# A DLRM tower on one core: other sample chunks in the top layer, and the orders of all engines rewritten for them

## Chip, cores, metric

One core of one Trainium2 chip. The metric is device time in microseconds (us). Times of kernels are medians of repeated executions; rows are of one profiled execution.

## What is computed

```python
e = stack([tbl_f[ids[:, f]] for f in range(50)], axis=1)      # 512 samples, 50 fields, 16 numbers each
z = einsum('bid,bjd->bij', e, e)[:, upper triangle]           # 1225 products of pairs for each sample
h = concatenate([z, dense_ctx], axis=1)                       # 1241 columns
h = maximum(h @ W_top1 + b_top1, 0)                           # 1241 -> 512
h = maximum(h @ W_top2 + b_top2, 0)                           # 512 -> 256
y = h @ W_top3                                                # 256 -> 1
```

Everything is float32.

## The kernel before, in words

**Two sources of embeddings.** The 23 fields with small tables are picked by one-hot matmuls in the first 44 us. The other 27 fields are gathered: GpSimd (POOL) issues 108 indirect DMAs (line 274), each for 128 rows of 16 numbers. Eight of them fill one block of `emb` (four the last, half block), and each block has its own semaphore `gathered[j]`.

**16 steps.** A step `k` is 32 samples and needs 108 gathered rows, so it ends inside some block (`pieces_of`): step 8 needs block 7, step 9 block 8, step 10 block 9, steps 11 and 12 block 10, step 13 block 11, step 14 block 12 and step 15 the half block 13. For each step:

- `turn_step(k)` (TensorE, PE, lines 355 to 361) transposes the gathered rows into the one PSUM tile `tr`. It waits for the gathers of the block.
- `place_left(k)` (ScalarE, ACT, line 550) copies `tr` to `xt`.
- `lay_out(k)` (ACT, line 558) and `spread(k)` (VectorE, DVE, line 665) lay `xt` out block-diagonally in `bd`, which has two buffers. `lower(k)` splits the eight copies of a step between them: six on DVE for k in `EARLY`, otherwise five.
- `multiply(k)` (PE, lines 452 to 463) makes the products of pairs in `gram`; ACT (line 597) and DVE (line 741) copy a half each to `z`.

**The top layer, in chunks of steps.** `CHUNKS` lists the steps of each chunk; a chunk is 32 samples times its steps. For a chunk `c`:

- `top1(c, start, stop)` (PE, lines 384 to 398) multiplies `z` by `W_top1` over K1 = 13 blocks of rows. A chunk in `SPLIT` has 128 samples and goes as three one-pass products (`z_lo` by `w1_hi`, `z_hi` by `w1_lo`, `z_hi` by `w1_hi`), after `split_z(c)` (ACT line 576, DVE line 721) and `split_w1` (ACT line 534, DVE line 631) have made the parts. Any other chunk goes as float32, and chunks of 64 or 32 samples put two or four of the 13 blocks side by side in the columns of the array (`ways`); the thirteenth is shared out (line 384).
- `copy_h1(c)` (ACT line 566 or DVE line 674) copies the result, `turn(c)` (PE, line 407) transposes it, and `relu_h1(c)` (DVE, lines 686 and 689) adds up the ways and applies the maximum.
- `top2(i)` (PE, line 421) is the second layer of a group of chunks (`GROUPED`), `last(i)` (DVE, lines 700 and 705) its maximum and the product with `W_top3`, `turn_y(i)` (PE, line 430) and `lay_y` (DVE, line 713) make a row of it, and one DMA stores that row (line 306).

**The order is written by hand.** Each engine runs its instructions strictly in the order of the program. PE, ACT and DVE each walk k = 0 to 15, with two lists: `middle[k]` is run before PE's `multiply(k)` (on ACT and DVE before the copy of step k's products), `after[k]` behind it. On PE the walk is

```python
for k in range(STEPS):
    if k and k not in EARLY:
        turn_step(k)
    if k + 1 in EARLY:
        turn_step(k + 1)
    # middle[k], then multiply(k), then after[k]
```

So a step's `turn_step` stands behind all of the `after` list of the step ahead of it. A stage in a list can wait (for a copy, for `z`), and everything behind it on the engine then waits too.

Of the kernel before, what the change touches and what calls it, by code (L numbers as in the profile page):

```python
# [24 lines left out]
P = 128  # L25
# [31 lines left out]
    return [(j, at - j * P) for j in range(at // P, (at + STEP_ROWS - 1) // P + 1)]  # L57


EARLY = [*range(1, 8), 12]  # L60
H1, H2 = 512, 256
MS = H1 // P
K1 = 13
# [8 lines left out]
LAST_OWN = {0: (0, 1, 2), 1: (3, 4, 5), 2: (6, 7, 8), 3: (9,)}  # L72


CHUNKS = [range(0, 2), range(2, 6), range(6, 10), range(10, 14), range(14, 15), range(15, 16)]
GROUPED = [[0], [1], [2], [3], [4, 5]]
SPLIT = [2, 3]
PIECES = [slice(0, 2), slice(2, 7), slice(7, K1)]
Z_PIECES = [slice(0, 32), slice(32, 80), slice(80, P)]

# [1 line left out]
def lower(k):  # L82

    return 6 if k in EARLY else 5

# [57 lines left out]
def build(nc, table, idx, picked_ids, tabs_in, const_in, rest_in, w1_in, w2_in, b2_in,  # L143
# [4 lines left out]
    with ExitStack() as ctx:  # L148
# [66 lines left out]

        h1_of = [h1p] * (len(CHUNKS) - 1) + [gram[:, STEPS % 2, 0, :]]
        h2_of = [h2p] * (len(GROUPED) - 1) + [gram[:, STEPS % 2, 1, 0:H2]]
# [27 lines left out]
        def turned_at(i):  # L245

            n = samples(*GROUPED[i])
            at = 256 + (P if i == len(GROUPED) - 1 else 0)
            return h2p[0:1, at:at + n]

        def samples(*chunks):
            return sum(len(CHUNKS[c]) for c in chunks) * PER_STEP

# [56 lines left out]
        def _(pe):  # L310
# [35 lines left out]
            def turn_step(k):  # L346

                if k:
                    pe.wait_ge(xt_ready, k)
                parts = pieces_of(k)  # L350
                for j, at in parts:
                    pe.wait_ge(gathered[j], 16 * (GROUPS if j < FULL else GROUPS // 2))
                    chosen = const[:, C_ID + at:C_ID + at + STEP_ROWS]
                    if j < FULL:
                        mm = nc.tensor.matmul(tr[:, 0:STEP_ROWS], emb[:, j, :], chosen,  # L355
                                              start=j == parts[0][0], stop=j == parts[-1][0])
                        continue
                    low = const[0:HALF, C_ID + at:C_ID + at + STEP_ROWS]
                    high = const[HALF:P, C_ID + at + HALF:C_ID + at + HALF + STEP_ROWS]
                    nc.tensor.matmul(tr[0:HALF, 0:STEP_ROWS], emb[0:HALF, j, 0:HALF], low, start=False, stop=True)  # L360
                    mm = nc.tensor.matmul(tr[HALF:P, 0:STEP_ROWS], emb[HALF:P, j, 0:HALF], high, start=False, stop=True)
                mm.then_inc(turned, 1)

            def top1(c, start=0, stop=K1):


                n = samples(c)
                at = CHUNKS[c][0] * PER_STEP
                ways = P // n
                if start == 0:  # L370
                    pe.wait_ge(z_a, CHUNKS[c][-1] + 1)
                    pe.wait_ge(z_b, CHUNKS[c][-1] + 1)
                    if 0 < c < len(CHUNKS) - 1:
                        pe.wait_ge(h1_copied, c)
# [3 lines left out]
                for k in range(start, stop):  # L378
                    if c not in SPLIT:
                        spare = ways > 1 and K1 % ways == 1  # L380
# [10 lines left out]
                    if k == 0:  # L391
                        pe.wait_ge(z_lo_ready, len(Z_PIECES) * (SPLIT.index(c) + 1))
                    for part in PIECES:
                        if k == part.start and c == SPLIT[0]:
                            pe.wait_ge(w1_lo_ready, part.stop)
# [30 lines left out]
            def turn_y(i):  # L426

                pe.wait_ge(y_ready, i + 1)
                n = samples(*GROUPED[i])
                nc.tensor.matmul(turned_at(i), y[0:n, i:i + 1], const[0:n, C_ID:C_ID + n],  # L430
                                 start=True, stop=True).then_inc(y_turned, 1)
# [35 lines left out]
            for g in range(PICKED):  # L467
                pick_rows(g)
                if g % PER == 1 and g > PER:
# [1 line left out]
            turn_step(0)  # L471
            add_up(len(BATCHES) - 1)

            middle = {8: [(top1, 1, 4, 7)], 9: [(top1, 1, 10, 12)], 10: [(top1, 2, 0, 3)], 11: [(top1, 2, 5, 8)],
                      13: [(top1, 2, 12), (turn, 2)], 14: [(top1, 3, 4, 8)], 15: [(start_with_bias,), (turn, 3), (top1, 4, 0, 4)]}
            after = {2: [(top1, 0, 0, 4)], 3: [(top1, 0, 4, 8)], 4: [(top1, 0, 8)], 5: [(turn, 0)],
                     6: [(top1, 1, 0, 4)], 7: [(top2, 0)], 8: [(top1, 1, 7, 10)],
                     9: [(turn_y, 0), (top1, 1, 12), (turn, 1)],
                     10: [(top2, 1), (top1, 2, 3, 5)], 11: [(top1, 2, 8, 9)], 12: [(turn_y, 1), (top1, 2, 9, 12)],
                     13: [(top2, 2), (top1, 3, 0, 4)], 14: [(turn_y, 2), (top1, 3, 8)],  # L480
                     15: [(top1, 4, 4), (top1, 5, 0, 4), (turn, 4), (top1, 5, 4), (top2, 3, 0, 1), (turn, 5),
                          (top2, 3, 1), (top2, 4), (turn_y, 3), (turn_y, 4)]}
            for k in range(STEPS):
                if k and k not in EARLY:
                    turn_step(k)
                if k + 1 in EARLY:
                    turn_step(k + 1)
# [7 lines left out]
        def _(act):  # L495
# [50 lines left out]
            def place_left(k):  # L546

                act.wait_ge(turned, k + 1)
                src = tr[:, 0:STEP_ROWS].rearrange("p (b f) -> p b f", f=GATHERED)
                nc.scalar.copy(xt[:, k, :, PICKED:FIELDS], src).then_inc(xt_ready, 1)  # L550

            def lay_out(k):

                if k >= NBD:
                    act.wait_ge(gram_ready, k - NBD + 1)
                act.wait_ge(xt_ready, k + 1)
                for o in range(lower(k), GROUPS):
                    cp = nc.scalar.mul(bd[:, k % NBD, o, :, :], xt[:, k, :, 0:FIELDS],  # L558
                                       const[:, C_MASK + o:C_MASK + o + 1])
                cp.then_inc(bd_high, 1)  # L560
# [8 lines left out]
            def split_z(c):  # L569
                at = CHUNKS[c][0] * PER_STEP  # L570
                if c > SPLIT[0]:
                    act.wait_ge(h1_ready, c)
                act.wait_ge(z_b, CHUNKS[c][-1] + 1)
                act.wait_ge(z_a, CHUNKS[c][-1] + 1)
                for part in Z_PIECES:
                    nc.scalar.copy(z_hi[:, part, :], z[:, at + part.start:at + part.stop, :]).then_inc(z_hi_ready, 1)

            middle = {3: [(split_w1, 0)], 4: [(split_w1, 1)], 5: [(split_w1, 2)], 6: [(split_w1, 3, 4)],
                      7: [(split_w1, 5, 6)], 8: [(split_w1, 7, 8, 9)], 9: [(split_w1, 10, 11, 12)]}
            after = {4: [(copy_h1, 0)], 9: [(copy_h1, 1), (split_z, 2)], 13: [(split_z, 3)], 15: [(copy_h1, 4), (copy_h1, 5)]}  # L580
            place_left(0)
            for t in range(len(BATCHES)):
                if PER * (t + 1) + 4 >= PICKED:
# [3 lines left out]
            for k in range(STEPS):  # L587
                if k and k not in EARLY:
                    place_left(k)
                    lay_out(k)  # L590
                if k + 1 in EARLY:
                    place_left(k + 1)
# [9 lines left out]
        def _(dve):  # L602
# [56 lines left out]
            def spread(k):  # L659

                dve.wait_ge(xt_ready, k + 1)
                if k >= NBD:
                    dve.wait_ge(gram_ready, k - NBD + 1)
                for o in range(lower(k)):
                    cp = nc.vector.tensor_scalar(bd[:, k % NBD, o, :, :], xt[:, k, :, 0:FIELDS],  # L665
                                                 const[:, C_MASK + o:C_MASK + o + 1], None, ALU.mult)
                cp.then_inc(bd_low, 1)
# [47 lines left out]
            def split_z(c):  # L715
                if c > SPLIT[0]:
                    dve.wait_ge(h1_ready, c)
                at = CHUNKS[c][0] * PER_STEP
                for i, part in enumerate(Z_PIECES):
                    dve.wait_ge(z_hi_ready, len(Z_PIECES) * SPLIT.index(c) + i + 1)  # L720
                    nc.vector.tensor_tensor(z_lo[:, part, :], z[:, at + part.start:at + part.stop, :],  # L721
                                            z_hi[:, part, :].bitcast(fp32), ALU.subtract).then_inc(z_lo_ready, 1)

            middle = {10: [(relu_h1, 1)], 13: [(relu_h1, 2)], 14: [(last, 2)], 15: [(relu_h1, 3)]}
            after = {3: [(split_w1, 0)], 4: [(split_w1, 1)], 5: [(relu_h1, 0), (split_w1, 2)],
                     6: [(split_w1, 3, 4)], 7: [(last, 0), (split_w1, 5, 6)], 8: [(split_w1, 7, 8, 9)],
                     9: [(split_z, 2), (split_w1, 10, 11, 12)], 10: [(lay_y, 0), (last, 1)], 12: [(lay_y, 1), (copy_h1, 2)],
                     13: [(split_z, 3)], 14: [(lay_y, 2), (copy_h1, 3)],
                     15: [(relu_h1, 4), (relu_h1, 5), (last, 3), (last, 4), (lay_y, 3, 4)]}
            spread(0)  # L730
            for k in range(STEPS):
                if k and k not in EARLY:
                    spread(k)
# [69 lines left out]
```

## Time and profile before

| | |
|---|---|
| median of 3 runs | 170.87 us (170.06 to 171.35) |
| the profiled execution's own time | 170.61 us |
| its span | 168.8 us |
| mean granted TensorE clock | 0.909 |
| PE busy | 126.8 us (75%) |
| POOL busy | 109.0 us (65%) |
| DVE busy | 81.8 us (48%) |
| ACT busy | 54.7 us (32%) |

The span runs from the first to the last instruction that the profile shows; the execution's own time is 1.8 us longer. Times of rows are us from the start of the span. A granted clock of 1.00 is 2.4 GHz, 0.50 is 1.2 GHz. Matmuls overlap in the rows, so the pace of a run of them is read from their starts. A float32 matmul appears as two records, a one-pass matmul as one.

### The profile page before, as it was taken

What the parts mean: (1) busy time and instruction counts of PE and PEld (TensorE: products, weight loads), DVE (VectorE), ACT (ScalarE), POOL (GpSimd) and SP (SyncE); (2) the same over time, 40 slices, a digit from 0 to 9 for tenths busy, and PEclk for the clock granted to TensorE, in tenths of its full rate; (3) what the DMA queues carried; (4) which work ended last, traced back from release to release, by engine and by line L of the source; (5) the groups of instructions that cost most, each with busy time, mean ns of one, the idle gap of its engine ahead of it and who ended that gap; (6) DMA issues with size and microseconds to landing.
All of it is one profiled execution on the core that took longest, in us unless ns stands there. A gap on an engine that the chain in (4) does not pass through costs nothing.

```text
span 168.8 us, 3770 instructions
## 1 busy us (share of the span) xinstructions
PE 126.8 (75%) x1556; PEld 88.3 (52%) x1556; DVE 81.8 (48%) x203; ACT 54.7 (32%) x121; POOL 109.0 (65%) x112
## 2 busy tenths in 40 slices
PE   0018699998579092694999919578799698999994
PEld 0015337656366060644566715367698488996452
DVE  2048999897474050437607503491261541416233
ACT  3226545522643040433606007530150340304110
POOL 2787877777777777777777777777777777200000
PEclk9999759999999958589699996969999969999999
DMA  6499979940000000000010000000000000000000
GB/s 136 125 343 363 398 223 440 395 107 8 6 13 12 6 8 6 10 12 6 6 12 4 10 8 6 6 6 11 6 12 8 6 10 7 4 4 0 4 0 0
DMA packets 7186, 11.59 MB, mean 69 GB/s; under 512 B 2465, under 2 KB 5121, under 8 KB 6914
## 3 DMA queue, kind: packets, MB, share of 16 engines
q1 hardware_dynamic: 3282, 9.59, 15.6%
q0 software_dynamic: 3456, 0.89, 5.2%
q10 hardware_dynamic: 432, 0.87, 1.8%
q8 instruction: 12, 0.20, 0.5%
q14 instruction: 4, 0.03, 0.1%
HBM read 11.32 MB, written 0.03 MB: 67 GB/s over the span
## 4 chain that ended last, share of the span: by engine, by line
POOL 57%; issue 18%; PE 17%; DVE 3%; DMA 3%; ACT 1%; DVEq 0%; ACTq 0%
POOL emb L274 57%; PE h1p L396 3%; PE h1p L397 2%; PE h1p L398 2%; PE h1p L388 2%; PE gram L388 2%; PE gram L452 2%; DMA emb<-in_table,rows 1%; DMA ids<-in_idx 1%; DVE z_lo L721 1%; PE gram L421 1%; PE h1tp L407 1%; DVE bd L665 1%; PE h2p L421 1%; PE tr L355 1%
## 5 line engine op out<-in xcount | busy, mean ns | idle before, releaser
L274 POOL DMA_INDIRECT emb<-in_table,rows x108 | 108.8, 1007 | 35.7 <-issue 32.6
L665 DVE TENSOR_SCALAR bd<-xt,const 128x200 f32<-128x200 f32 x88 | 23.3, 331 | 34.2 <-ACT xt L550 31.9
L355 PE MATMUL tr<-const,emb 128*128 128x108 f32 x56 | 12.5, 316 | 19.8 <-DMA emb<-in_table,rows 19.3
L388 PE MATMUL h1p<-w,z 128*128 128x512 f32 (+2 forms) x74 | 26.8, 711 | 0.0
L326 PE MATMUL gram<-onehot,hi 128*128 128x512 f32 x23 | 12.1, 524 | 14.2 <-DVE onehot L649 13.1
L355 PEld LDWEIGHTS tr<-const,emb 128*128 128x128 f32 x56 | 9.3, 203 | 25.5 <-DMA emb<-in_table,rows 21.0
L550 ACT COPY xt<-tr 128x108 f32<-128x108 f32 x16 | 4.0, 251 | 55.3 <-PE tr L355 50.3
L452 PE MATMUL gram<-bd,xt 128*32 128x80 f32 x512 | 18.4, 253 | 2.3 <-DVE bd L665 2.3
L624 DVE SCALAR_TENSOR_TENSOR masked<-z,const,gram 128x512 f32<-128x512 uint8 x23 | 16.8, 739 | 2.7 <-PE gram L326 2.7
L452 PEld LDWEIGHTS gram<-bd,xt 128*32 128x32 f32 x512 | 13.2, 118 | 7.3 <-DVE bd L665 3.6
L558 ACT ACTIVATE bd<-xt,const 128x200 f32<-128x200 f32 x40 | 15.9, 453 | 1.4
L457 PE MATMUL gram<-bd,xt 128*32 128x24 f32 (+1 forms) x512 | 16.2, 195 | 0.0
L326 PEld LDWEIGHTS gram<-onehot,hi 128*128 128x128 f32 x23 | 5.2, 228 | 20.4 <-issue 14.5
L457 PEld LDWEIGHTS gram<-bd,xt 128*32 128x32 f32 x512 | 15.8, 120 | 0.0
L388 PEld LDWEIGHTS h1p<-w,z 128*128 128x128 f32 (+2 forms) x74 | 11.7, 236 | 7.1 <-issue 5.7
L741 DVE COPY z<-gram 128x208 f32<-128x208 f32 x16 | 5.9, 369 | 18.2 <-PE gram L463 18.1
L396 PE MATMUL h1p<-w_hi,z_lo 128*128 128x512 f32 x26 | 13.2, 508 | 0.7 <-DVE z_lo L721 0.7
L397 PE MATMUL h1p<-w_lo,z_hi 128*128 128x512 f32 x26 | 11.3, 435 | 0.0
L398 PE MATMUL h1p<-w_hi,z_hi 128*128 128x512 f32 x26 | 11.2, 432 | 0.0
L597 ACT COPY z<-gram 128x208 f32<-128x208 f32 x16 | 5.2, 327 | 16.6 <-PE gram L463 16.5
L326 PE MATMUL gram<-onehot,lo 128*128 128x512 f32 x23 | 10.5, 456 | 0.0
L396 PEld LDWEIGHTS h1p<-w_hi,z_lo 128*128 128x128 f32 x26 | 9.0, 345 | 1.5 <-issue 1.0
(73 smaller groups left out, 168.8 us busy)
## 6 DMA issues: line engine op xcount, KB each, us to landing
z<-scratch SPq DMA_DIRECT2D x3, 768.0 KB, 6.6
emb<-in_table,rows POOLq DMA_INDIRECT x108, 2.3
w<-in_w SPq DMA_DIRECT2D x1, 1536.0 KB, 10.1
w<-in_w SPq DMA_DIRECT2D x1, 1280.0 KB, 6.9
w<-in_w SPq DMA_DIRECT2D x2, 512.0 KB, 3.9
w<-in_tabs SPq DMA_DIRECT2D x1, 896.0 KB, 6.7
w<-in_tabs SPq DMA_DIRECT2D x1, 832.0 KB, 8.2
z<-scratch SPq DMA_DIRECT2D x1, 640.0 KB, 10.7
```

Of the source, the lines that this page charges most:

```text
L274: pool.indirect_dma_start(out=emb[:, k, o * DIM:(o + 1) * DIM], out_offset=None, in_=table[:, :], in_offset=bass.IndirectOffsetOnAxis(ap=r ...
L326: mm = nc.tensor.matmul(pick[:, g % 4, :], part[:, at, :], moving, start=i == 0, stop=i == len(terms) - 1)
L355: mm = nc.tensor.matmul(tr[:, 0:STEP_ROWS], emb[:, j, :], chosen, start=j == parts[0][0], stop=j == parts[-1][0])
L388: mm = nc.tensor.matmul(h1_of[c][n * w:n * (w + 1), :], z[:, at:at + n, k], w1[:, k, :], start=k < ways, stop=k + ways >= K1 - spare)
L396: nc.tensor.matmul(h1p[:, :], z_lo[:, :, k], w1_hi[:, k, :], start=k == 0, stop=False)
L397: nc.tensor.matmul(h1p[:, :], z_hi[:, :, k], w1_lo[:, k, :], start=False, stop=False)
L398: mm = nc.tensor.matmul(h1p[:, :], z_hi[:, :, k], w1_hi[:, k, :], start=False, stop=k == K1 - 1)
L452: nc.tensor.matmul(pairs_at(k, b, QUAD * t)[:, :, 0:SET], xt[:, k, b, SET * t:SET * t + QUAD], moving[:, :, SET * t:SET * (t + 1)], start= ...
L457: nc.tensor.matmul(pairs_at(k, b, QUAD * q)[:, :, SET:SET + n], xt[:, k, b, SET * t:SET * t + QUAD], moving[:, :, SET * t + c:SET * t + c ...
L558: cp = nc.scalar.mul(bd[:, k % NBD, o, :, :], xt[:, k, :, 0:FIELDS], const[:, C_MASK + o:C_MASK + o + 1])
L624: nc.vector.scalar_tensor_tensor(out=masked[:, g % NMK, :], in0=qh[:, 1, g, :], scalar=const[:, C_H:C_H + 1], in1=pick[:, g % 4, :], op0=A ...
L665: cp = nc.vector.tensor_scalar(bd[:, k % NBD, o, :, :], xt[:, k, :, 0:FIELDS], const[:, C_MASK + o:C_MASK + o + 1], None, ALU.mult)
```

## The change

Chunks before: 64, 128, 128, 128, 32 and 32 samples, the third and fourth of them split. Chunks after: 128, 128, 128, 64, 32 and 32, the second and third split. `EARLY` shrinks from steps 1 to 7 and 12 to steps 1 to 4, so steps 5 to 7 and 12 are turned at their own place, and have five of the eight copies on DVE. The lists of PE, ACT and DVE are new;  No DMA and no gather is changed, nor the number of steps. `turned_at` places the last group's row behind the one ahead of it.

```diff
-EARLY = [*range(1, 8), 12]
+EARLY = range(1, 5)
-CHUNKS = [range(0, 2), range(2, 6), range(6, 10), range(10, 14), range(14, 15), range(15, 16)]
+CHUNKS = [range(0, 4), range(4, 8), range(8, 12), range(12, 14), range(14, 15), range(15, 16)]
 GROUPED = [[0], [1], [2], [3], [4, 5]]
-SPLIT = [2, 3]
+SPLIT = [1, 2]
 # turned_at
-            at = 256 + (P if i == len(GROUPED) - 1 else 0)
+            at = 256 + (samples(*GROUPED[i - 1]) if i == len(GROUPED) - 1 else 0)
 # PE
-            middle = {8: [(top1, 1, 4, 7)], 9: [(top1, 1, 10, 12)], 10: [(top1, 2, 0, 3)], 11: [(top1, 2, 5, 8)],
-                      13: [(top1, 2, 12), (turn, 2)], 14: [(top1, 3, 4, 8)], 15: [(start_with_bias,), (turn, 3), (top1, 4, 0, 4)]}
-            after = {2: [(top1, 0, 0, 4)], 3: [(top1, 0, 4, 8)], 4: [(top1, 0, 8)], 5: [(turn, 0)],
-                     6: [(top1, 1, 0, 4)], 7: [(top2, 0)], 8: [(top1, 1, 7, 10)],
-                     9: [(turn_y, 0), (top1, 1, 12), (turn, 1)],
-                     10: [(top2, 1), (top1, 2, 3, 5)], 11: [(top1, 2, 8, 9)], 12: [(turn_y, 1), (top1, 2, 9, 12)],
-                     13: [(top2, 2), (top1, 3, 0, 4)], 14: [(turn_y, 2), (top1, 3, 8)],
-                     15: [(top1, 4, 4), (top1, 5, 0, 4), (turn, 4), (top1, 5, 4), (top2, 3, 0, 1), (turn, 5),
-                          (top2, 3, 1), (top2, 4), (turn_y, 3), (turn_y, 4)]}
+            middle = {7: [(turn, 0)], 11: [(turn, 1)], 13: [(top1, 2, 12)], 14: [(top1, 3, 10)]}
+            after = {3: [(top1, 0, 0, 2)], 4: [(top1, 0, 2, 6)], 5: [(top1, 0, 6, 12)], 6: [(top1, 0, 12)],
+                     7: [(top2, 0)], 8: [(top1, 1, 0, 6)], 9: [(turn_y, 0), (top1, 1, 6, 12)], 10: [(top1, 1, 12)],
+                     11: [(top2, 1), (top1, 2, 0, 4)], 12: [(turn_y, 1), (top1, 2, 4, 12)],
+                     13: [(turn, 2), (top1, 3, 0, 6), (top2, 2), (top1, 3, 6, 10)],
+                     14: [(turn_y, 2), (turn, 3), (top1, 4), (start_with_bias,), (top2, 3), (turn, 4)],
+                     15: [(top1, 5), (turn_y, 3), (turn, 5), (top2, 4), (turn_y, 4)]}
 # ACT
-            middle = {3: [(split_w1, 0)], 4: [(split_w1, 1)], 5: [(split_w1, 2)], 6: [(split_w1, 3, 4)],
-                      7: [(split_w1, 5, 6)], 8: [(split_w1, 7, 8, 9)], 9: [(split_w1, 10, 11, 12)]}
-            after = {4: [(copy_h1, 0)], 9: [(copy_h1, 1), (split_z, 2)], 13: [(split_z, 3)], 15: [(copy_h1, 4), (copy_h1, 5)]}
+            middle = {3: [(split_w1, 0)], 4: [(split_w1, 1, 2)], 5: [(split_w1, 3, 4, 5)], 6: [(split_w1, 6, 7, 8)],
+                      7: [(split_w1, 9, 10, 11, 12)]}
+            after = {6: [(copy_h1, 0)], 7: [(split_z, 1)], 10: [(copy_h1, 1)], 11: [(split_z, 2)], 14: [(copy_h1, 4)],
+                     15: [(copy_h1, 5)]}
 # DVE
-            middle = {10: [(relu_h1, 1)], 13: [(relu_h1, 2)], 14: [(last, 2)], 15: [(relu_h1, 3)]}
-            after = {3: [(split_w1, 0)], 4: [(split_w1, 1)], 5: [(relu_h1, 0), (split_w1, 2)],
-                     6: [(split_w1, 3, 4)], 7: [(last, 0), (split_w1, 5, 6)], 8: [(split_w1, 7, 8, 9)],
-                     9: [(split_z, 2), (split_w1, 10, 11, 12)], 10: [(lay_y, 0), (last, 1)], 12: [(lay_y, 1), (copy_h1, 2)],
-                     13: [(split_z, 3)], 14: [(lay_y, 2), (copy_h1, 3)],
-                     15: [(relu_h1, 4), (relu_h1, 5), (last, 3), (last, 4), (lay_y, 3, 4)]}
+            middle = {7: [(relu_h1, 0)], 11: [(relu_h1, 1)], 13: [(copy_h1, 2)], 14: [(last, 2)]}
+            after = {3: [(split_w1, 0)], 4: [(split_w1, 1, 2)], 5: [(split_w1, 3, 4, 5)], 6: [(split_w1, 6, 7, 8)],
+                     7: [(split_w1, 9, 10, 11, 12), (split_z, 1)], 8: [(last, 0)], 10: [(lay_y, 0)],
+                     11: [(split_z, 2), (last, 1)], 12: [(lay_y, 1)], 13: [(relu_h1, 2)],
+                     14: [(copy_h1, 3), (lay_y, 2), (relu_h1, 3), (last, 3), (relu_h1, 4)],
+                     15: [(relu_h1, 5), (last, 4), (lay_y, 3, 4)]}
```

## Rows read from the trace of the kernel before

**Rows 1.** The page's chain of work that ended last, shares of the span.

```profile
POOL 57%; issue 18%; PE 17%; DVE 3%; DMA 3%; ACT 1%; DVEq 0%; ACTq 0%
```

**Rows 2.** Timeline of POOL: last gather of block 10, and of half block 13.

```profile
118.85 0.94 POOL L274 DMA_INDIRECT emb<-in_table,rows  x1 [0.30 <-issue]
...
143.94 0.94 POOL L274 DMA_INDIRECT emb<-in_table,rows  x1 [0.30 <-issue]
```

**Rows 3.** Timeline of PE: `turn_step` of 11, of 15, the bias matmul.

```profile
121.20 0.47 PE L355 MATMUL tr<-const,emb 128*128 128x108 f32 x2 [0.64 <-DMA emb<-in_table,rows]
...
152.17 0.36 PE L355 MATMUL tr<-const,emb 128*128 128x108 f32 x2
...
152.79 0.64 PE L439 MATMUL gram<-b,ones 1*64 1x256 f32 x2
```

**Rows 4.** Windows: stretch, length, busy time of PE and others, clock, DMA.

```profile
121.20:152.20 31.00, 28.53 (x364) 25.68 (x365) 11.37 (x35) 8.31 (x22) 18.05 (x19) 0.94 0.06 7
```

**Rows 5.** Timeline of all engines: one step's ACT copy, DVE copies, products, `z`.

```profile
121.71 0.25 ACT L550 COPY xt<-tr 128x108 f32<-128x108 f32 x1 [5.54 <-PE tr L355]
...
124.86 0.35 PE L452 MATMUL gram<-bd,xt 128*32 128x80 f32 x8
...
126.05 0.37 DVE L741 COPY z<-gram 128x208 f32<-128x208 f32 x1 [1.17 <-PE gram L463]
...
144.12 1.31 DVE L665 TENSOR_SCALAR bd<-xt,const 128x200 f32<-128x200 f32 x5 [4.33 <-ACT xt L550]
```

**Rows 6.** Timeline of PE: split `top1`, then 64 samples, then 32 samples.

```profile
129.26 0.42 PE L396 MATMUL h1p<-w_hi,z_lo 128*128 128x512 f32 x1
...
130.02 0.42 PE L396 MATMUL h1p<-w_hi,z_lo 128*128 128x512 f32 x1
...
51.78 1.15 PE L388 MATMUL h1p<-w,z 128*64 128x512 f32 x4
...
54.15 0.47 PE L355 MATMUL tr<-const,emb 128*128 128x108 f32 x2
...
157.69 1.11 PE L388 MATMUL gram<-w,z 128*32 128x512 f32 x8
...
161.44 0.70 PE L421 MATMUL h2p<-w,h1t 128*128 128x256 f32 x2
```

**Rows 7.** Timeline of ACT and DVE: the splitting of `z` for one chunk.

```profile
107.52 1.77 ACT L576 CAST z_hi<-z 128x416 fp32r<-128x416 f32 x3
...
108.10 2.14 DVE L721 TENSOR_TENSOR z_lo<-z,z_hi 128x416 fp32r<-128x416 f32 x3 [2.08 <-ACT z_hi L576]
```

**Rows 8.** Timeline of DVE and PE: copy, transposes and maximum of a chunk, second layer.

```profile
132.69 0.69 DVE L674 COPY h<-h1p 128x512 f32<-128x512 f32 x1 [3.68 <-PE h1p L398]
...
133.43 0.66 PE L407 MATMUL h1tp<-const,h 128*128 128x128 f32 x4 [0.79 <-DVE h L674]
...
159.43 0.69 DVE L686 TENSOR_REDUCE h1s<-h1tp 128x128 f32<-128x512 f32 x1 [3.04 <-PE h1tp L407]
...
164.09 1.94 PE L421 MATMUL gram<-w,h1t 128*64 128x256 f32 x8
...
166.07 0.42 DVE L705 SCALAR_TENSOR_TENSOR h2w<-gram,w 64x256 f32<-64x256 f32 x1 [0.98 <-PE gram L421]
...
166.86 0.35 DVE L713 COPY emb<-h2p 1x192 f32<-1x192 f32 x1 [0.36 <-PE h2p L430]
```

**Rows 9.** Windows of PE alone: stretch, length, busy, granted clock, DMA.

```profile
110.96:114.10 3.14, 3.14 (x8) 0.50 0.07 5
...
132.50:134.60 2.10, 0.80 (x5) 1.00 0.08 8
134.60:138.20 3.60, 3.55 (x72) 0.53 0.09 11
```

**Rows 10.** Timeline of DVE and POOL: a gather beside DVE's splitting of `w1`.

```profile
89.40 1.28 DVE L631 TENSOR_TENSOR w_lo<-w,w_hi 128x512 fp32r<-128x512 f32 x2
...
90.25 2.18 POOL L274 DMA_INDIRECT emb<-in_table,rows  x1 [0.30 <-issue]
```

## The prediction, made before the changed kernel was run

> **What bounds the kernel now.** I read the chain of waits first. It gives POOL more than half of the span and PE less than a fifth [rows 1]: POOL issues one gather after the other, and the chain moves to PE only near the end. The timeline of POOL shows the last gather of block 10 at 118.9 and of half block 13 at 143.9 [rows 2]. A gather can be used 2.35 us after its start: PE's turn of step 11, which waited for block 10, begins at 121.2 [rows 3]. Twenty gathers lie between the two starts, 1.25 us each, so a block of eight takes ten us. The data of steps 11 and 12 are there at 121.2, of step 13 at 131.2, of step 14 at about 141.2 and of step 15 at 143.9 + 2.35 = 146.3. But PE turns step 15 only at 152.2 [rows 3], six us late, and from 121.2 to 152.2 it is busy for 28.5 of 31 us [rows 4]. So behind 121.2 PE, with what its order makes it wait for, sets the end; the data do so no more. From 121.2 to the end are 47.6 us, from step 15's turn to the end 16.6.
>
> The question is then: how much PE work lies behind 121.2 in the new order, what waits stand in it, and how long is the tail behind step 15's turn.
>
> **Prices.** *A step.* From the start of `turn_step` to the copy in `xt` 0.75 us (121.20 to 121.96), then five DVE copies, 1.31: from turn to `multiply` 2.15 with nothing in between. `multiply` takes PE 1.1 us (124.86 to where the next stage starts), and the DVE half of `z` is ready 1.55 after its start (126.42) [rows 3, 5]. *A split chunk.* Three products take 0.76 us (129.26 to 130.02), 13 of them 10.0 [rows 6]. *64 samples in float32.* Four blocks and the shared thirteenth took 2.37 us (51.78 to 54.15) [rows 6]; the remaining eight go in pairs, and I take 0.86 a pair, from the 32-sample form below, so 5.8 in all. *32 samples.* From 157.69 to 161.44 are 3.75 us, with four transposes (0.6) inside, so 3.1 for a chunk; that is three rounds of 0.86 and the thirteenth [rows 6]. *Splitting z.* From the start on ACT to the end on DVE 2.7 us [rows 7]. *The rest of a chunk.* Copy 0.7, four transposes 0.6, DVE's sum and maximum 0.95, second layer 1.9 (its 64-wide form), the bias 0.6, and from the end of the last second layer to the end of the span 168.8 - (164.09 + 1.94) = 2.75 [rows 3, 8].
>
> **Before step 11.** Gathers are not touched and every step up to 10 waits for them. Chunk 0 ends after step 6, chunk 1 after step 10; the top layer between gathers 8, 9 and 10 is at most six split blocks, 4.6 us (7.7 at the low clock) plus 4 for the step, in gaps of ten. So PE is idle again when block 10 lands: block 9 lands ten us ahead at 111, step 10 and one block of `top1` take 4.8 at most, and nothing is to do from 115.8. Chunk 0 in float32 and the smaller `EARLY` are hidden here and I price them at nothing; were the cover gone, each us that PE came late to 121.2 would be a us at the end. The splits of `w1` and of `z` for chunk 1 lie between 69 and 93, before their readers. What is lost is the clock: the stretch behind the wait for block 9 ran at 0.50 [rows 9], and here PE idles 5.4 us ahead of block 10.
>
> **From 121.2 on, by the order of the lists** (us from the span's start):
>
> - Step 11: turned 121.2 and `turn(1)` done by 123; products at 123.6 at the low clock, `z` at 126.0. Chunk 2 is now steps 8 to 11, so all its 10 us come after this. It needs its split: 126.05 + 2.7 = 128.8. `top2(1)` lies beside that. Four blocks, 3.1: 131.9.
> - Step 12: its data came with step 11's, but its turn stands behind those blocks: 131.9. It is not in `EARLY` any more, and `middle[12]` is empty, so PE idles until the copies of `bd` are done: products at 134.1 to 135.2. Then `turn_y(1)` and eight blocks: 141.6.
> - Step 13: turned 141.6, ten us after its data. One block, products at 143.9 to 145.0, `z` at 145.4; `copy_h1(2)` and `turn(2)` beside it. First half of chunk 3, 3.2: 148.7. `top2(2)` 1.9: 150.6. Two pairs 1.7: 152.3.
> - Step 14: turned 152.3, eleven us late. One pair, then products at 154.5 to 155.6. DVE has `last(2)`, then `z` at 156.0, then `copy_h1(3)` until 156.7. `turn(3)` queues for that copy, and `top1(4)`, the bias, `top2(3)`, `turn(4)` and `turn_step(15)` queue behind `turn(3)`: 157.3, 160.4, 161.0, 162.9, 163.5.
> - Step 15: turned at 163.5, 17 us after its data, where it was 152.2 before. On DVE `last(3)` (from 162.9) and `relu_h1(4)` stand ahead of `spread(15)`, so `bd` is ready at 163.8 + 0.95 + 1.3 = 166.1; products to 167.2, `z` 167.7. Now nothing is left to lie beside anything: `top1(5)` 170.8, copy 171.4, `turn(5)` 172.0, DVE 172.95, `top2(4)` 174.9, end 177.7.
>
> That is 8.9 us over the 168.8 of before, with full clock from 128 on. Where it comes from: PE work between 121.2 and the end is nearly the same (about 2 us more, since chunk 2 is wholly there and `top2(1)` too, against a chunk 3 that costs 5.8 in place of 10). The remaining seven are waits: 1.7 ahead of `multiply(12)`, 0.9 each ahead of 11, 13 and 14, 1.1 for `copy_h1(3)`, 2.0 ahead of `multiply(15)`, and the last chunk's chain, which had chunk 4 and `top2(3)` beside it before.
>
> **The clock.** The trace shows what such waits do: PE was busy for 0.8 of the 2.1 us to 134.6, and the 3.6 us behind ran at 0.53, with products and a second layer in them [rows 9]. One such drop costs half of its stretch, 1.8 us. The new order has five places of this kind (from 132, 143, 154, 164, 171). None would be 177.7; all at 1.8 would add 9, but a drop that meets a wait costs less, and the 31 us from 121.2 had a mean clock of 0.94 with waits of this kind in them [rows 4]. I take one: 177.7 + 1.8 = 179.5 of span. With the 1.8 around the span the time is 181.3. The profiled execution had 170.6 against a median of 170.9, so I leave it there: **181.3 us**, 6% slower.
>
> **A rule on the gathers.** Next to DVE's splitting of `w1` and the copies behind it one gather took 2.18 us in place of 0.94 [rows 10]. The new order packs splits, `z_lo` and `spread(8)` into one stretch from 87 to 93, and takes others out of 93 to 111. From the one row a long gather costs 1.24; block 10 would land between 1.2 earlier and 1.2 later, and the end moves with it. The Trainium skill (SBUF — State Buffer, "Who interferes with whom") says that a VectorE operation in a two-port mode holds the port pair that it shares with GpSimd for the whole instruction, and GpSimd, which writes the descriptors of these gathers, is shut out. By that rule denser DVE work speaks for the later end; the trace bears it out by that one row, while the two gathers of rows 2 took 0.94.
>
> **Rivals.**
>
> 1. *The waits cost no clock*, and some are shorter than I add them: 177.7 + 1.8 = 179.5, with two waits of about one us gone 177.5. For it: outside that one drop the 31 us of rows 4 kept the clock (half of 3.6 us lost in 31 is 0.94). Chance 0.25.
> 2. *The clock drops in three or more places*, the last chunk's chain among them: 179.5 + 3 x 1.8 = 184.9. For it: the tail behind 163 has PE idle for about 4 of 11 us. Against: drops need not meet PE work. Chance 0.18.
> 3. *Gathers late* by the port, one long one ahead of 121.2: 181.3 + 1.2 = 182.5. Chance 0.05.
> 4. *Not slower: PE takes no wait behind 121.2.* The place is `turn_step(15)`. The work ahead of it is turns of steps 11 to 14 (2.0), four `multiply` (4.4), `top1` 10.0 + 5.8 + 3.1, `top2` three times (5.7), four `turn` (2.4), the bias and two `turn_y` (1.0): 34.4. Without a wait it would come at 155.6, and with the tail of 14.2 behind it (163.5 to 177.7) end at 169.8, so 171.6: no change. It gets faster from the point where that turn starts before 154.6. For it: float32 chunk 3 is cheaper than the split one was, and the shape of the rounds may hide a copy. Against: each wait above is a data dependence that no work in the lists covers. Chance 0.04, and 0.03 more for a time under 169.2, if I have mispriced chunk 3 or the data overlap by more than I see.
>
> The forecast with about one drop has the rest, 0.45.
>
> **How the numbers follow.** A measurement of this kernel can tell about 1% from no change. Slower by over 1%: 0.93. Within 1%: 0.04. Faster by over 1%: 0.03. The range reaches down to the first rival with the gathers 1.2 earlier (177.5 - 1.2 = 176.3) and up to the second (184.9): 176.3 to 185.
>
> **What would show it.** In the new profile `turn_step(12)` starts at about 132, of 13 at 142, of 14 at 152 and of 15 at 163.5 without a wait for a gather; PE waits for `bd` ahead of `multiply(12)` and `multiply(15)` for 1.7 to 2 us; DVE runs `last(3)`, `relu_h1(4)`, `spread(15)` back to back; from step 15's turn to the end are 14 us or more. The last gather stays at about 144. It is wrong if step 15 is turned before 155, if chunk 3's 64 samples take under 4 us or over 8, or if PE is still at work on chunk 1 when block 10 lands, which would be slower still.

## The result, and the profile after

The changed kernel takes 181.35 us (median; 179.92 to 182.05) against 170.8 in the runs that were taken beside it: ratio 1.061, 95% interval 1.053 to 1.069. Its profiled execution took 181.27 us with a span of 179.5. So it is slower by 6%, as forecast (181.3). All ratios compare fast runs alone, those within 1.5% of the fastest run of their kernel.

The chain of waits of the changed kernel, shares by engine:

```profile
POOL 49%; PE 22%; issue 16%; DVE 7%; DMA 3%; ACT 1%; DVEq 0%; ACTq 0%
```

The gathers' share of the chain shrank from [rows 1]. Before, the chain stayed on POOL up to the last gather of block 11 and reached PE with step 13's turn (two pieces of the chain, before):

```profile
128.84 2.39 DMA emb<-in_table,rows
...
131.28 0.47 PE tr L355 x2
```

In the changed kernel it leaves POOL one block earlier, at the last gather of block 10, and runs over PE and DVE from there:

```profile
118.49 2.27 DMA emb<-in_table,rows
```

So in the kernel before the data of step 13 still counted, until 131; in the changed kernel nothing behind block 10 does. The last gather is where it was [rows 2]:

```profile
118.49 0.94 POOL L274 DMA_INDIRECT emb<-in_table,rows  x1 [0.30 <-issue]
...
143.73 0.95 POOL L274 DMA_INDIRECT emb<-in_table,rows  x1 [0.30 <-issue]
```

Next PE's timeline behind block 10. It answers to [rows 3] and shows `turn_step` (L355) of steps 11 to 15, the products of 11, 12 and 15 (L452), and the start of chunk 2's `top1` (L396) and of chunk 5's (L388):

```profile
120.81 0.76 PE L355 MATMUL tr<-const,emb 128*128 128x108 f32 x2 [3.96 <-DMA emb<-in_table,rows]
...
123.22 0.50 PE L452 MATMUL gram<-bd,xt 128*32 128x80 f32 x8 [0.80 <-DVE bd L664]
...
128.50 0.61 PE L396 MATMUL h1p<-w_hi,z_lo 128*128 128x512 f32 x1 [0.60 <-DVE z_lo L720]
...
131.77 0.37 PE L355 MATMUL tr<-const,emb 128*128 128x108 f32 x2
133.81 0.34 PE L452 MATMUL gram<-bd,xt 128*32 128x80 f32 x8 [1.67 <-DVE bd L664]
...
141.35 0.59 PE L355 MATMUL tr<-const,emb 128*128 128x108 f32 x4
...
152.41 0.69 PE L355 MATMUL tr<-const,emb 128*128 128x108 f32 x4
...
157.00 0.66 PE L407 MATMUL h1tp<-const,h 128*128 128x128 f32 x4 [0.96 <-DVE h L673]
...
163.50 0.37 PE L355 MATMUL tr<-const,emb 128*128 128x108 f32 x2
...
166.07 0.35 PE L452 MATMUL gram<-bd,xt 128*32 128x80 f32 x8 [1.87 <-DVE bd L664]
...
167.77 1.95 PE L388 MATMUL gram<-w,z 128*32 128x512 f32 x8 [0.56 <-DVE z L740]
...
173.14 0.66 PE L407 MATMUL h1tp<-const,h 128*128 128x128 f32 x4 [0.50 <-ACT h L564]
174.84 1.94 PE L421 MATMUL gram<-w,h1t 128*64 128x256 f32 x8 [1.04 <-DVE h1t L688]
```

Only the first `turn_step` waits for a gather. The other four have no bracket: their data lay ready, and PE was not there. Step 15 is turned at 163.5, about 17 us after its last gather landed. From there the bracketed waits follow one another. PE's waits from 121 to the end, before first, after second (waited for, us in total, times, longest):

```profile
PE h1tp L407 <- DVE h L674: 0.8, 1, 0.8
PE h1p L396 <- DVE z_lo L721: 0.7, 1, 0.7
PE tr L355 <- DMA emb<-in_table,rows: 0.6, 1, 0.6
PE gram L452 <- DVE bd L665: 0.6, 1, 0.6
PE tr L355 <- ACT xt L550: 0.3, 1, 0.3
PE h2p L430 <- DVE h2w L705: 0.2, 1, 0.2
```

```profile
PE gram L452 <- DVE bd L664: 5.7, 5, 1.9
PE tr L355 <- DMA emb<-in_table,rows: 4.0, 1, 4.0
PE gram L421 <- DVE h1t L688: 1.0, 1, 1.0
PE h1tp L407 <- DVE h L673: 1.0, 1, 1.0
PE h1p L396 <- DVE z_lo L720: 0.6, 1, 0.6
PE gram L388 <- DVE z L740: 0.6, 1, 0.6
PE h2p L430 <- DVE h2w L704: 0.5, 1, 0.5
PE h1tp L407 <- ACT h L564: 0.5, 1, 0.5
```

Without the wait for block 10 itself these are 2.6 us before and 9.9 after. Behind step 15's turn PE waited 0.2 us before, for the last row of `y`, and 4.5 us after. The windows answer to [rows 4, 9]; columns as there, PE and others, then clock:

```profile
121.20:152.20 31.00, 27.19 (x301) 22.04 (x300) 9.90 (x28) 7.03 (x18) 18.00 (x19) 0.91 0.07 7
...
163.50:167.70 4.20, 1.84 (x76) 1.41 (x74) 2.83 (x11) 1.75 (x5) 0.00 (x0) 1.00 0.02 4
167.70:170.00 2.30, 2.23 (x20) 1.01 (x24) 0.00 (x0) 0.00 (x0) 0.00 (x0) 0.51 0.00 0
170.00:172.40 2.40, 2.40 (x21) 0.53 (x14) 0.00 (x0) 0.00 (x0) 0.00 (x0) 0.76 0.00 0
```

Behind 4.2 us in which PE was busy for 1.84, the clock fell to the lower level just as the last chunk's `top1` began.

### The profile page after: what moved, and what is told of

It is laid out like the page before. It is cut to its first block, busy times and chain, and to the rows that moved or that the text cites. A ratio compares the mean times of both kernels' runs of the same rounds, so it can differ in the third digit from the quotient of the medians.

```text
span 179.5 us, 3770 instructions
## 1 busy us (share of the span) xinstructions
PE 128.8 (72%) x1556; PEld 90.9 (51%) x1556; DVE 80.3 (45%) x199; ACT 56.3 (31%) x125; POOL 108.7 (61%) x112
## 4 chain that ended last, share of the span: by engine, by line
POOL 49%; PE 22%; issue 16%; DVE 7%; DMA 3%; ACT 1%; DVEq 0%; ACTq 0%
POOL emb L274 49%; PE h1p L388 4%; DVE bd L664 3%; PE gram L452 3%; PE gram L388 2%; PE h2p L421 2%; PE h1p L396 2%; PE h1p L397 2%; PE h1p L398 2%; DMA emb<-in_table,rows 1%; DMA ids<-in_idx 1%; PE tr L355 1%; DVE z_lo L720 1%; PE gram L421 1%; PE h1tp L407 1%
## 5 line engine op out<-in xcount | busy, mean ns | idle before, releaser
L664 DVE TENSOR_SCALAR bd<-xt,const 128x200 f32<-128x200 f32 x84 | 21.8, 326 | 52.6 <-ACT xt L548 50.4
L452 PE MATMUL gram<-bd,xt 128*32 128x80 f32 x512 | 19.2, 261 | 18.1 <-DVE bd L664 18.1
L452 PEld LDWEIGHTS gram<-bd,xt 128*32 128x32 f32 x512 | 13.7, 122 | 23.2 <-DVE bd L664 21.4
L388 PE MATMUL h1p<-w,z 128*128 128x512 f32 (+2 forms) x74 | 24.5, 655 | 0.5 <-ACT z L596 0.5
L355 PE MATMUL tr<-const,emb 128*128 128x108 f32 x56 | 11.4, 310 | 12.1 <-DMA emb<-in_table,rows 12.0
L355 PEld LDWEIGHTS tr<-const,emb 128*128 128x128 f32 x56 | 9.8, 214 | 16.5 <-DMA emb<-in_table,rows 13.0
L556 ACT ACTIVATE bd<-xt,const 128x200 f32<-128x200 f32 x44 | 17.3, 453 | 1.4
L457 PE MATMUL gram<-bd,xt 128*32 128x24 f32 (+1 forms) x512 | 16.6, 198 | 0.0
L457 PEld LDWEIGHTS gram<-bd,xt 128*32 128x32 f32 x512 | 16.4, 126 | 0.0
L388 PEld LDWEIGHTS h1p<-w,z 128*128 128x128 f32 (+2 forms) x74 | 11.4, 233 | 5.5 <-issue 3.0
L396 PE MATMUL h1p<-w_hi,z_lo 128*128 128x512 f32 x26 | 13.0, 501 | 0.6 <-DVE z_lo L720 0.6
L396 PEld LDWEIGHTS h1p<-w_hi,z_lo 128*128 128x128 f32 x26 | 9.0, 347 | 1.5 <-issue 1.0
```

The lines of the kernel that those rows point to most:

```text
L388: mm = nc.tensor.matmul(h1_of[c][n * w:n * (w + 1), :], z[:, at:at + n, k], w1[:, k, :], start=k < ways, stop=k + ways >= K1 - spare)
L396: nc.tensor.matmul(h1p[:, :], z_lo[:, :, k], w1_hi[:, k, :], start=k == 0, stop=False)
L452: nc.tensor.matmul(pairs_at(k, b, QUAD * t)[:, :, 0:SET], xt[:, k, b, SET * t:SET * t + QUAD], moving[:, :, SET * t:SET * (t + 1)], start= ...
L457: nc.tensor.matmul(pairs_at(k, b, QUAD * q)[:, :, SET:SET + n], xt[:, k, b, SET * t:SET * t + QUAD], moving[:, :, SET * t + c:SET * t + c ...
```

## The experiments

Two theories stood against each other. *Order:* each wait and each stage in PE's queue behind block 10 is on the path, the placing of steps 15 and 12 above all. *Chunks:* the other chunk sizes carry the loss and the order hardly matters. Ratios are to the kernel before, in runs on the same chip.

**e1: the new tail order alone, on the chunks of before**

```diff
-  after[14] = (turn_y, 2), (top1, 3, 8)
-  middle[15] = (start_with_bias,), (turn, 3), (top1, 4, 0, 4)
-  after[15] = (top1, 4, 4), (top1, 5, 0, 4), (turn, 4), (top1, 5, 4), (top2, 3, 0, 1), (turn, 5), (top2, 3, 1), (top2, 4), ...
+  after[14] = (turn_y, 2), (top1, 3, 8), (turn, 3), (top1, 4), (start_with_bias,), (top2, 3), (turn, 4)
+  after[15] = (top1, 5), (turn_y, 3), (turn, 5), (top2, 4), (turn_y, 4)
```

ACT's and DVE's lists for steps 14 and 15 go with it.

> The chunks of before, with only the end of the lists put into the new order: turn(3), top1(4), the bias, top2(3) and turn(4) between multiply(14) and turn_step(15), and DVE's last(3) and relu_h1(4) ahead of spread(15). Theory (the order around step 15 costs by itself): step 15's turn moves from 152.2 to about 160 and 14.3 us follow, so the span is 174 to 176 in place of 168.8, 5 to 7 us slower. Rival (the chunk sizes carry the loss, the order of the tail only rearranges PE work): within 1.5 us of before.

Measured: 175.92 us, ratio 1.029 (1.022 to 1.035), span 175.3. PE's timeline shows step 15's turn, its products and the last chunk:

```profile
159.07 0.37 PE L355 MATMUL tr<-const,emb 128*128 128x108 f32 x2
...
161.82 0.35 PE L452 MATMUL gram<-bd,xt 128*32 128x80 f32 x8 [2.04 <-DVE bd L664]
...
163.51 1.95 PE L388 MATMUL gram<-w,z 128*32 128x512 f32 x8 [0.56 <-DVE z L740]
```

The same two waits and the same slow start of the last chunk as in the changed kernel, with the old chunks. The tail order alone costs 2.9%, about 5 us of the 10.5.

**e2: step 12 back in `EARLY`**

```diff
-EARLY = range(1, 5)
+EARLY = [*range(1, 5), 12]
```

> The changed kernel with step 12 put back into EARLY. Theory (each wait behind 121.2 is on the path): the 1.7 us that PE waits for bd ahead of multiply(12) and the 0.4 us of its turn go, and 0.3 come back through the later z of step 11: span 179.5 - 1.7 = 177.8, about 1% faster than the changed kernel, 4.2 to 5% slower than before. Rival (the wait is taken back by a later one): the same 6% slower as the changed kernel.

Measured: 178.87 us, ratio 1.049 (1.044 to 1.055), span 176.3. The wait ahead of step 12's products is gone, and step 15 is turned at 162.0, 1.5 us earlier than in the changed kernel. The other 1.7 us of its span are the clock: in this execution it did not fall in the last chunk, whose `top1` took 3.0 us and not 4.6, although PE had waited just as long before it. The intervals of e2 and of the changed kernel (from 1.053) overlap a little, so the times leave the size of this gain open; its place is shown by the turn.

**e3: step 15 turned straight behind `multiply(14)`**

```diff
-  after[14] = (turn_y, 2), (turn, 3), (top1, 4), (start_with_bias,), (top2, 3), (turn, 4)
-  after[15] = (top1, 5), (turn_y, 3), (turn, 5), (top2, 4), (turn_y, 4)
+  after[14] = (turn_y, 2)
+  middle[15] = (turn, 3), (top1, 4), (start_with_bias,)
+  after[15] = (top2, 3), (turn, 4), (top1, 5), (turn_y, 3), (turn, 5), (top2, 4), (turn_y, 4)
```

On DVE `last(3)` and `relu_h1(4)` go behind step 15, and `relu_h1(3)` and, on ACT, `copy_h1(4)` go to `middle[15]`.

> The changed kernel with step 15 turned straight behind multiply(14), its products ahead of top2(3) and turn(4), and DVE's last(3) and relu_h1(4) behind spread(15). Theory: the 1.9 us ahead of multiply(15), the 0.6 us for its z and the low clock behind them go, and the turn lies in the wait for copy_h1(3): span 179.5 - 4.8 = 174.7, that is 3.5% slower than before. If the clock drop comes all the same, 176.3. Rival (chunk sizes): at most 1 us gained.

Measured: 177.2 us, ratio 1.040 (1.033 to 1.047), span 174.5. No wait for `bd` or `z` of step 15 is left, and the last chunk runs from 164.47. So about 4 us of the loss in the median are this placing of step 15, with the order on DVE that goes with it. The span fell by 5.0; 1.6 of that is the clock, which stayed at 1.00 in the last chunk's `top1` here (3.0 us in place of 4.6).

**e4: both edits**

> The changed kernel with both edits: step 12 in EARLY and step 15 turned straight behind multiply(14). Theory (the waits add up along PE's queue): their gains add: span 174.5 - 1.7 = 172.8, ratio to before 1.024 to 1.030; what is left over before, some 4 us, is the PE work that chunk 2 (steps 8 to 11) puts behind the gathers of block 10. Rival (chunk sizes are harmless and the order alone was to blame): within 1% of before.

Measured: 175.41 us, ratio 1.029 (1.022 to 1.036), span 173.6. The order alone was not all to blame: 2.9% are left with both placings mended. The ratio is in the range expected for gains that add, and the median is 1.8 us below e3's. The two profiled executions differ by 0.9 us of span only: block 10's turn is at 121.3 against 120.65 in e3, and the stretch at the low clock behind it came later and ran into chunk 2's products. A window of e4 (PE alone: stretch, length, busy, clock, DMA):

```profile
128.40:131.60 3.20, 3.20 (x12) 0.77 0.07 13
```

In the changed kernel and in e3 chunk 2's products had the full clock from 128.5 on. From step 15's turn (154.9) to the end are 18.7 us here, 16.6 before: what stays there is a last chunk with nothing beside its copy, its maximum and its last row, 2.0 us of waits:

```profile
PE gram L421 <- DVE h1t L688: 1.0, 1, 1.0
PE h2p L430 <- DVE h2w L704: 0.5, 1, 0.5
PE h1tp L407 <- ACT h L565: 0.5, 1, 0.5
```

The rest, 154.9 against 152.2 [rows 3], lies between the turns of step 11 and of step 15. Windows of PE alone over that stretch, before first, then e4:

```profile
121.20:152.17 30.97, 28.50 (x364) 0.94 0.06 7
```

```profile
121.31:154.88 33.57, 31.13 (x379) 0.90 0.06 6
```

PE is busy for 2.6 us more and waits as long as before. By the mean clocks about half of the 2.6 is time at the low clock and half is more work; that is an estimate from these two lines.

**e9: e4 with four of chunk 2's 13 blocks left out**

```diff
                 for k in range(start, stop):
+                    if c == 2 and 1 <= k <= 4:
+                        continue
```

> The kernel with both edits (step 12 early, step 15 turned at once), and blocks 1 to 4 of the 13 of chunk 2's first layer left out, so twelve products of 0.256 us less behind the gathers of block 10. Theory (what is left over before is PE work of chunk 2 queued ahead of all later steps): all 3.1 us come off: 173.6 - 3.1 = 170.5 of span, ratio 1.005 to 1.015. Rival (the data of steps 13 to 15 or DVE's queue set the end there): 1 us or less comes off.

Measured: 172.36 us, ratio 1.013 (1.008 to 1.018), span 170.6: 3.0 us less than e4 for 3.1 us of products. The first step turned behind the missing blocks shows no wait for gathers, nor does any later one. So chunk 2's work, which the new chunk sizes put wholly behind block 10 (before, five of its blocks lay ahead), is on the path one to one, and the data of steps 13 to 15 still are not.

**e10: more PE work ahead of block 10**

```diff
-                     10: [(top1, 1, 12)],
+                     10: [(top1, 1, 12), (fill, 26, 11)],
```

`fill` transposes a constant into the free tile `tr`; nobody reads it.

> The changed kernel with 26 transposes of a constant into the free tile tr behind chunk 1's last top1, so that PE works for some 3.5 us more while it waits for block 10. Theory (work ahead of block 10 is covered, and its wait costs only the clock behind it): not slower; the clock from 121 to 124 is 1.00, step 11's products take 1.1 us in place of 1.9, and z of step 11, its split and all behind it come 1.0 us earlier: ratio about 1.055. Rival (PE work ahead of block 10 is on the path, chunk 1 in step 8 to 10 too): 3 us slower, 1.08.

Measured: 180.3 us, ratio 1.059 (1.054 to 1.065), span 178.2. The 26 transposes took 3.9 us (115.5 to 119.4) and cost nothing, so what lies ahead of block 10 is covered. Windows of this kernel (stretch, length, PE busy, clock, DMA):

```profile
117.00:121.00 4.00, 3.39 (x27) 0.91 0.11 7
121.00:124.50 3.50, 2.24 (x75) 1.00 0.09 11
124.50:127.50 3.00, 1.43 (x7) 1.00 0.14 8
```

In the changed kernel a window over the same place shows the lower clock:

```profile
120.80:127.00 6.20, 5.40 (x79) 0.52 0.07 7
```

Chunk 2 starts at 127.2 in place of 128.5; 0.4 of that is an earlier gather, 0.9 the clock. It pays only that much since a wait for `z_lo` ends the stretch. The median gained 1.0 us, which the intervals don't tell from nothing.

**e6: PE kept busy while it waits for step 15's `bd`**

```diff
+FILL = 7
...
+                if k == STEPS - 1:
+                    pe.wait_ge(xt_ready, STEPS)
+                    for _ in range(FILL):
+                        nc.tensor.transpose(tr[:, 0:P], const[:, C_ID:C_ID + P], const[:, C_ID:C_ID + P])
                 multiply(k)
```

> The changed kernel with seven transposes of a constant into the free tile tr while PE waits for bd of step 15; their result is read by nobody. Clock theory: PE's idle time ahead of multiply(15) is what lets the granted clock fall in the last chunk's top1; with the fill it stays at 1.00 there and top1(5) takes 3.1 us in place of 4.6: span 177.9, ratio 1.045 to 1.055. Rival (the clock falls at any rate, or falls in some executions only, whatever PE does in this wait): no change from 1.06, and the clock of 167 to 171 below 0.8 again.

Measured: 179.87 us, ratio 1.058 (1.050 to 1.066), a little above the range expected; span 178.2. The clock stayed up (window of e6: PE and others, then the clock):

```profile
168.00:170.00 2.00, 1.82 (x24) 1.04 (x28) 0.03 (x1) 0.00 (x0) 0.00 (x0) 1.00 0.00 0
```

That settles the price (`top1(5)` 3.0 us, span 1.3 less) and not the cause. e2 had no fill and kept the clock as well; the changed kernel, e1 and e10 lost it. Whether a wait of this length drops the clock differs from one execution to the next.

**e5: a split that need not wait, on the kernel before**

```diff
-  ACT and DVE: after[13] = (split_z, 3)
+  ACT and DVE: middle[13] = (split_z, 3, 0, 2)      # pieces 0 and 1 of three
+               after[13]  = (split_z, 3, 2)         # piece 2
```

> The kernel of before, with two of the three pieces of z of its last split chunk (80 of 128 samples, ready after step 12) split ahead of step 13's copy of z, in place of behind it. If PE's waits set the end already before the change: the wait ahead of top1(3) shrinks by 1.4 us (139.94 to about 138.5) and the span is 167.4, 0.8% faster. Rival (later waits or the clock take it back): no change within 0.3%.

Measured: 169.37 us against 169.0 in the runs of before that the ratio compares; ratio 1.002 (0.998 to 1.007). In the profiled execution `top1(3)` starts at 138.2 in place of 139.9 and the span is 167.0, yet the ratio can't tell it from before. The step moved as expected; a gain is not shown.

**e7 and e8: the end of chunk 2 ahead of step 13, with and without fills**

```diff
-  9: (turn_y, 0), (top1, 1, 12), (turn, 1)          10: (top2, 1), (top1, 2, 3, 5)
-  middle[11] = (top1, 2, 5, 8)                      11: (top1, 2, 8, 9)
-  12: (turn_y, 1), (top1, 2, 9, 12)                 middle[13] = (top1, 2, 12), (turn, 2)
-  13: (top2, 2), (top1, 3, 0, 4)
+  9: (turn_y, 0), (top1, 1, 12), (fill, 3), (turn, 1), (fill, 14)      10: (top2, 1), (top1, 2, 3, 7)
+  middle[11] = (top1, 2, 7, 9)                                         11: (top1, 2, 9, 10)
+  12: (turn_y, 1), (top1, 2, 10), (fill, 4), (turn, 2)                 middle[13] = (top2, 2)
+  13: (fill, 7), (top1, 3, 0, 4)
```

DVE has `relu_h1(2)` and the split's first pieces behind `copy_h1(2)` of step 12. e8 is the same with no `fill`.

> The chunks of before, order mended where PE waits behind block 9: chunk 2's top1, turn(2) and the early pieces of chunk 3's split come ahead of step 13's gathers, top2(2) covers the wait for bd of step 13, and transposes of a constant into the free tile tr fill three waits to hold the clock. Theory (PE's backlog and waits behind 121 set the end): step 13's products at 133.4 in place of 134.65 and top1(3) from 136.6 in place of 139.9: span 165.4, 2% faster than before. Rival (the fill or the order delays a step): same as before.

> The same order without the fills. If the order alone carries the gain: within 0.5 us of the kernel with fills. If the clock does: it falls at 111 and again near 130 or 135, PE reaches block 11 about 1 us late, and the span is 1 to 2 us longer (166.5 to 167.5).

Measured: with fills 169.21 us, ratio 0.9945 (0.991 to 0.998); without 170.2 us (median of the four runs that the ratio compares; the other eight took 171.8 to 172.8), ratio 1.000 (0.995 to 1.006). So no gain is shown for the order by itself; with the waits filled it is 0.6%, not the 2% expected. The two intervals overlap, so what the fills alone are worth is not shown. The profile of e7 shows where it stuck: `multiply(13)` at 135.1 and not 133.4, because DVE had the maximum and the split's pieces ahead of step 13's copies, and then

```profile
138.61 0.62 PE L396 MATMUL h1p<-w_hi,z_lo 128*128 128x512 f32 x1 [1.46 <-DVE z_lo L728]
```

**e11: that order mended**

```diff
-  PE:  middle[13] = (top2, 2)                        13: (fill, 7), (top1, 3, 0, 4)
+  PE:                                                13: (top2, 2), (top1, 3, 0, 4)
-  DVE: 12: (lay_y, 1), (copy_h1, 2), (relu_h1, 2), (split_z, 3, 0, 2)
+  DVE: 12: (lay_y, 1), (copy_h1, 2), (relu_h1, 2)    middle[13] = (split_z, 3, 0, 2)
```

> The mended order with fills, in which PE waited 1.5 us for z_lo ahead of top1(3) because DVE had the split's first two pieces ahead of step 13's copies of bd. Here spread(13) comes first and top2(2) goes behind multiply(13). Theory: products of step 13 at 133.9 in place of 135.1, top1(3) at 137.0 in place of 138.6, span 165.8, ratio 0.985. Rival (the gain is taken back behind step 13): 0.995 as with the first order.

Measured: 168.84 us, ratio 0.991 (0.987 to 0.995), span 167.1: the fastest of the study and better than both kernels, by 0.9% where 1.5% was expected. PE waits for `z_lo` 0.4 us in place of 1.5, and `top1(3)` starts at 137.9:

```profile
137.93 0.61 PE L396 MATMUL h1p<-w_hi,z_lo 128*128 128x512 f32 x1 [0.38 <-DVE z_lo L728]
```

## Why the prediction came out

**The bound.** That PE's queue behind block 10, and no longer the data, sets the end: shown from both sides. 3.9 us of work ahead of block 10 cost nothing (e10), and 3.1 us behind it come off as 3.0 (e9). The prediction said the same of the kernel before, and there it was too early by a block: the chain of before stays on the gathers until 131.3, where PE turned step 13 as soon as block 11 had landed. In the changed kernel that turn comes at 141.4, so the slip did not touch the forecast. The Trainium skill (TensorE: Matmul & The Clock Gate, "The mechanism") says of matmuls that they run in "strict FIFO, no reordering". By that rule the trace agrees: four `turn_step` with data that had been there for 10 to 17 us stayed behind what the lists put ahead of them.

**The walk through the lists.** Starts as forecast and as measured in the changed kernel's trace:

| | forecast | measured |
|---|---|---|
| products of step 11 | 123.6 | 123.2 |
| first block of chunk 2 | 128.8 | 128.5 |
| turn of step 12 | 131.9 | 131.8 |
| products of step 12 | 134.1 | 133.8 |
| turn of step 13 | 141.6 | 141.4 |
| turn of step 14 | 152.3 | 152.4 |
| turn of step 15 | 163.5 | 163.5 |
| products of step 15 | 166.1 | 166.1 |
| `top1(5)` | 167.7 | 167.8 |
| `turn(5)` | 171.4 | 173.1 |
| end of the span | 177.7, and 1.8 for the clock | 179.5 |

The prices held: all but the pairs of 64 samples had a row of the same shape, and those were near. 64 samples in float32 took 3.2 us for the first six blocks (145.3 to 148.55), as priced from the pairs of 32.

**The clock.** One drop of 1.8 us was taken in one of five places. One came, at the last chunk, and cost 1.6 (4.6 us for `top1(5)` in place of 3.0). The agreement of the total is luck in that part: the same kernel ran from 179.9 to 182.05, and e2, with the same waits and no drop there, shows that rival 1 (no drop, 179.5) could have come as well. The low clock behind block 10 was forecast until 128 and lasted until about 126.8.

**Missed: the bill of waits.** One by one the waits were sized well: 1.7 forecast ahead of `multiply(12)` and 1.67 measured, 0.9 each ahead of 11, 13 and 14 against 0.80, 0.75 and 0.57, 1.1 for `copy_h1(3)` against 0.96, 2.0 ahead of `multiply(15)` against 1.87. But the step "the remaining seven are waits" does not add up as it stands. Its figures make 7.5 already, the last chunk's chain comes on top unpriced (2.6 measured), and the 2.6 us that PE waited behind block 10 in the kernel before are not taken off. The two slips cancel: 9.9 less 2.6 is 7.3. That the sum was near seven is luck in this part; the end of 177.7 did not rest on it but on the walk.

Put back, the pieces add as far as the runs can tell. Step 12 alone moved step 15's turn by 1.5 us (e2), the tail gave about 4 us of median in one direction (e3) and cost about 5 in the other (e1), and both together gave 5.9 (e4). What is then left, 4.8 us of span, is 2.7 at step 15's turn and 2.1 behind it. The prediction had PE's work behind block 10 as about 2 us more; the estimate under e4 makes it about half of the 2.7, with the clock as the other half. The 2.1 are waits. The prediction also had PE idle for 5.4 us ahead of block 10, and it was 4.0, since step 10 ran at the low clock; that lies ahead of block 10 and cost nothing.

**The rivals.** Gathers late by the port (rival 3): near 90 two gathers took longer beside DVE's splitting of `w1` and of `z`,

```profile
88.73 1.34 POOL L274 DMA_INDIRECT emb<-in_table,rows  x1 [0.30 <-issue]
...
91.62 1.52 POOL L274 DMA_INDIRECT emb<-in_table,rows  x1 [0.30 <-issue]
```

together 1.0 us, yet block 10 was turned 0.4 us earlier than before. From 44 us on, five gathers of the changed kernel and four of before took over 1.2 us, 2.3 and 2.4 us too long in all, so the new order moved these delays and did not add to them. All nine ran beside one of DVE's splits of `w1` or `z` (`tensor_tensor`); of the 21 in each kernel that ran beside copies of `bd` (`tensor_scalar`) and no split none did. The Trainium skill's rule on the shared port pair (SBUF — State Buffer, "Who interferes with whom"), which the prediction drew on, is for two-port modes; the same section says that `tensor_tensor` has none, and that with both inputs in SBUF it contends with GpSimd's reads. So the long gathers, the one of [rows 10] too, began beside another operation than the two-port rule is for, and what holds them stays open. Rival 4 (PE takes no wait behind block 10): refuted, PE waited for 9.9 us there. Rival 2 (three or more drops): not seen in the profiled execution.

## What to carry to other kernels

Where an engine's order is written by hand, walk it against the times at which data land, and look for the step that stands behind work which does not need it: here one `turn_step` placed behind five more stages cost 4 to 5 us, while its data lay ready for 17. Chunks should end so that the work of each falls into gaps in which the engine waits anyway; the same work moved behind the last gap costs its full length. And keep something independent beside the last chunk, or its copy, its maximum and its row each become a wait.

## What was not expected

- Whether the clock falls behind a short wait varies between executions of the same shape. With about 1.9 us of waiting ahead of step 15's products and 0.6 behind them it fell to the lower level in the changed kernel and in e1, when the last chunk's `top1` had begun, and in e10 already in step 15's products; in e2 it did not fall.
- With its waits filled by transposes nobody reads, e11 kept the full clock where the kernel before had 0.94 [rows 4]. A window of e11 over the same stretch (columns as there):

```profile
121.20:152.20 31.00, 28.15 (x378) 24.81 (x377) 13.14 (x40) 9.34 (x25) 18.40 (x20) 1.00 0.08 7
```

  That this is where its 0.9% come from was not separated from its order.
